# Selecting embedding rows on TensorE: two float32r matmuls on halves of a table, or one fp32 matmul on the whole table

## The chip, the core and the metric

The kernel runs on one core of a Trainium2 chip. What counts is the device time of one execution in microseconds (us), as the median of several runs. The profile is of one further execution.

## The reference

The model is the interaction part and the top of a recommendation network. For each of 2048 samples one row of 128 numbers is read from each of 26 tables by an index; all 27 vectors (26 rows and the dense features) are multiplied with each other in pairs, and the result goes through three layers.

```python
e = jnp.stack([tbl_0[ids[:, 0]], ..., tbl_25[ids[:, 25]]], axis=1)      # (2048, 26, 128)
sd = jnp.einsum('bfd,bd->bf', e, dense)
ss = jnp.einsum('bfd,bgd->bfg', e, e)
z = jnp.concatenate([dense, sd, ss[:, iu, ju]], axis=1)                 # iu, ju: pairs above the diagonal
h = jnp.concatenate([z, dense], axis=1)                                 # 128 + 351 + 128 = 607
h = jnp.maximum(h @ W_top1 + b_top1, 0.0)                               # 512
h = jnp.maximum(h @ W_top2 + b_top2, 0.0)                               # 256
y = h @ W_top3                                                          # 1
```

All is fp32. Twelve tables have 1000 rows; the others have 1250, 12500 or 125000.

## The kernel before

The samples are 16 tiles of 128; two tiles are a unit of 256. Rows come in two ways.

**Gathered tables.** For 17 of the 26 tables GpSimd starts an indirect DMA for each tile (line 365), which writes 128 rows into one of `ROWS_RING` = 40 buffers. TensorE transposes them in lots of four (line 556) into `turned`, and ScalarE copies each lot into `eT` (line 468), where the features of a tile lie with the 128 numbers on the partitions.

**Selected tables.** Nine tables of 1000 rows (`CHOICE`) are kept in SBUF, row r on partition r // 8 in cell r % 8, so on 125 partitions with 8 cells. For a unit the 256 indices of a table are spread over all partitions (`load_spread`, line 257). VectorE compares them with the row number that each partition holds in a cell (`make_part`, line 386), which gives a matrix of ones and zeros of 128 x 256 for each cell; four cells are a part, and `PARTS_RING` = 3 parts have buffers. TensorE multiplies the cell of the table by that matrix and adds up the eight cells in PSUM (`select`, lines 543 and 545): what comes out is the selected rows, already transposed. ScalarE copies them into `eT` (line 478). The type float32r is used for this: each table is split at the start into an upper part, which ScalarE writes by a cast (`upper_part`, line 455), and the rest, which VectorE writes by a subtraction (`lower_part`, line 392), and each cell takes one matmul with either. The tables land in pieces of `eT` and `gram`, which are not in use yet, by two transfers each (112 and 13 partitions, lines 267 and 268).

**The rest.** `multiply` (line 574) makes the products of four samples at a time, `copy_products` (line 497 on ScalarE, line 402 on VectorE) brings them into `gram`, `store` writes them to DRAM (line 283) and `bring_back` reads them with the pairs on the partitions (line 292). `layer` runs the three layers (lines 591, 596, 602, 607), with VectorE adding biases (lines 415 and 418).

**The order** is written out by hand. Unit 0 is selected ahead of the loop, with five lots of tile 0 between the tables (`EARLY_LOTS`). Then come 16 steps of 8 slots. Step s multiplies tile s - 1 in slots 0 and 2, transposes the lots of tile s, selects a share of unit (s + 1) // 2, and runs one piece of the layers of tile s - 2 in each slot. Selection thus runs through steps 1 to 14. Steps 15 and 16 have none, and the layers of the last tile stand behind step 16. SP's queue carries the spreads, stores, returns and all loads, in program order. Comparisons wait for `parts_used`, so VectorE runs at most three parts ahead of TensorE. GpSimd waits for a row buffer to be transposed, and the semaphores of its transfers allow three tiles.

Of the kernel before, what the change touches and what calls it, by code (L numbers as in the profile page):

```python
# [9 lines left out]
F32R = mybir.dt.float32r  # L10
# [23 lines left out]
CHOICE = [25, 24, 23, 22, 20, 18, 13, 12, 7]  # L34
PER_UNIT = [9] * 8
# [3 lines left out]
CP = SELECTED_ROWS // CELLS  # L39
# [28 lines left out]
ROWS_RING = 40  # L68
ET_RING = 4
IDS_RING = 4  # L70
PARTS_RING = 3
# [82 lines left out]
def dlrm_tower(nc, xT_in, ids_rows, ids_cols, tables, W_top1, b_top1, W_top2, b_top2, W_top3, out):  # L154
    N1, N2 = W_top1.shape[1], W_top2.shape[1]
    assert N1 == L1 * P and N2 == L2 * P and W_top1.shape[0] == 2 * P + PAIRS
    assert all(tables[t].shape[0] == SELECTED_ROWS == CP * CELLS for t in CHOICE)
# [3 lines left out]
    with ExitStack() as ctx:  # L161
# [6 lines left out]
        def sem(name):  # L168
            return ctx.enter_context(nc.semaphore(name))
# [6 lines left out]
        table_hi = sb("table_hi", [P, NS, CELLS, P], F32R)  # L176
        table_lo = sb("table_lo", [P, NS, CELLS, P], F32R)
        rows = sb("rows", [P, ROWS_RING, P])
        onehot = sb("onehot", [P, PARTS_RING, PART, UNIT], F32R)
# [15 lines left out]

        raws = [flat[:, k * CELLS * P:(k + 1) * CELLS * P] for flat, count in (
                    (eT[:, 2:4, :, :, :].rearrange("p t q i f -> p (t q i f)"), 6),
                    (gram[:, :, :, :, :].rearrange("p b i g q -> p (b i g q)"), 3)) for k in range(count)]
        RAWS = len(raws)
# [9 lines left out]
        raw_in = [sem(f"raw_in{k}") for k in range(NS)]  # L209
# [6 lines left out]
        table_hi_ready = sem("table_hi_ready")  # L216
        table_lo_ready = sem("table_lo_ready")
        w1d_ready = sem("w1d_ready")
        landed = [[sem(f"landed{i}_{n}") for n in range(NL)] for i in range(3)]
# [31 lines left out]
        def _(sp):  # L251
# [9 lines left out]
            def load_table(k):  # L261
                if k >= RAWS:
                    sp.wait_ge(table_hi_ready, k - RAWS + 1)
                    sp.wait_ge(table_lo_ready, k - RAWS + 1)
                raw = raws[k % RAWS]
                flat = tables[CHOICE[k]].rearrange("(p c) d -> p (c d)", p=CP)
                sp.dma_start(raw[0:112, :], flat[0:112, :]).then_inc(raw_in[k], 16)
                sp.dma_start(raw[112:CP, :], flat[112:CP, :]).then_inc(raw_in[k], 16)

# [35 lines left out]
            load_x(0)  # L305
            for k in range(3, NS):
                load_table(k)
                if k + 1 < PER_UNIT[0]:
                    load_spread(0, k + 1)
            load_x(1)  # L310
            for k in range(3):
# [11 lines left out]
                         allow_slow_non_contiguous=True).then_inc(w_in, 16)  # L323
            load_x(2)
# [24 lines left out]
        @block.gpsimd  # L349
        def _(pool):  # L350
            nc.gpsimd.iota(row_int[:, :], pattern=[[1, CELLS]], base=0, channel_multiplier=CELLS)\
              .then_inc(row_int_ready, 1)
            nc.gpsimd.memset(ident[:, :], 0.0).then_inc(ident_clear, 1)
            pool.wait_ge(ident_clear, 1)
            nc.gpsimd.affine_select(out=ident[:, :], in_=ident[:, :], compare_op=ALU.not_equal, fill=1.0,
                                    base=0, pattern=[[-1, P]], channel_multiplier=1).then_inc(ident_ready, 1)
            pool.wait_ge(ids_in, 16)
            for T in range(TILES):
                for n, lot in enumerate(lots(T)):
                    for f in lot:  # L360
                        at = FIRST_ROW[T] + f - 1
                        if at >= ROWS_RING:

                            pool.wait_ge(lots_turned, LOT_OF_ROW[at - ROWS_RING] + 1)
                        nc.gpsimd.indirect_dma_start(  # L365
                            out=rows[:, at % ROWS_RING, :], out_offset=None, in_=tables[TABLE_OF[f]],
                            in_offset=bass.IndirectOffsetOnAxis(
                                ap=ids[:, T, TABLE_OF[f]:TABLE_OF[f] + 1], axis=0),
                        ).then_inc(landed[T % 3][n], 16)

        @block.vector
        def _(dve):
# [16 lines left out]

            def lower_part(k):  # L390
                dve.wait_ge(table_hi_ready, k + 1)
                nc.vector.tensor_tensor(table_lo[0:CP, k, :, :].rearrange("p c d -> p (c d)"),
                                        raws[k % RAWS][0:CP, :],
                                        table_hi[0:CP, k, :, :].rearrange("p c d -> p (c d)").bitcast(F32),
                                        ALU.subtract).then_inc(table_lo_ready, 1)
# [27 lines left out]
            for k in range(NS):  # L423
                lower_part(k)
                if k < PER_UNIT[0]:
                    make_part(0, 2 * k)
                    make_part(0, 2 * k + 1)
# [24 lines left out]
        def _(act):  # L452
            def upper_part(k):
                act.wait_ge(raw_in[k], 32)
                nc.scalar.copy(table_hi[0:CP, k, :, :].rearrange("p c d -> p (c d)"), raws[k % RAWS][0:CP, :])\
                  .then_inc(table_hi_ready, 1)

# [32 lines left out]
            def copy_products(T, m):  # L490
                at = T * BATCHES + m
                if T == 0 and m == 0:
                    act.wait_ge(table_lo_ready, NS)
                if m < 2 and T >= 2:
                    act.wait_ge(gram_stored[T % 2], stored(T - 2))
                act.wait_ge(products_ready, at + 1)
                nc.scalar.copy(  # L497
                    gram[0:USED, T % 2, :, :, m * BATCH:(m + 1) * BATCH].rearrange("p i g k -> p k (i g)"),
                    product[m % 2][0:USED, 0:BATCH * PAIR * COLS].rearrange("p (k c) -> p k c", k=BATCH))\
                  .then_inc(products_out[1], 1)  # L500

            upper_part(0)
            upper_part(1)
            for k in range(PER_UNIT[0]):
                if k + 2 < NS:
                    upper_part(k + 2)
                copy_chosen(0, k)
                if k in EARLY_LOTS:
                    copy_lot(0, EARLY_LOTS[k])
# [17 lines left out]
        def _(pe):  # L527
            def select(u, cells):

                for q in cells:  # L530
# [3 lines left out]
                    if c == 0:  # L534
                        if k >= max(PER_UNIT[:u], default=0):
                            pe.wait_ge(table_hi_ready, k + 1)
                            pe.wait_ge(table_lo_ready, k + 1)
                        if i >= 2:
                            pe.wait_ge(chosen_out, i - 1)
                    if q % PART == 0:  # L540
                        pe.wait_ge(parts_made, at + 1)
                    hot = onehot[0:CP, at % PARTS_RING, q % PART, :]
                    nc.tensor.matmul(chosen_ps[i % 2][:, 0:UNIT], table_hi[0:CP, k, c, :], hot,  # L543
                                     start=(c == 0), stop=False)
                    last = nc.tensor.matmul(chosen_ps[i % 2][:, 0:UNIT], table_lo[0:CP, k, c, :], hot,  # L545
                                            start=False, stop=(c == CELLS - 1))
# [3 lines left out]
            def transpose_lot(T, n):  # L550
                L, lot = FIRST_LOT[T] + n, lots(T)[n]
                pe.wait_ge(landed[T % 3][n], 16 * sum(len(lots(t)[n]) for t in range(T % 3, T + 1, 3) if n < len(lots(t))))
# [86 lines left out]
EARLY_LOTS = {1: 0, 3: 1, 4: 2, 6: 3, 7: 4}  # L639
# [23 lines left out]
```

## Time and profile before

| what | value |
|---|---|
| median of 3 runs | 377.62 us (377.48 to 379.87) |
| the profiled execution | 380.66 us |
| span of its records | 378.9 us |
| TensorE busy | 339.5 us, 90% of the span |
| GpSimd busy | 261.5 us, 69% |
| VectorE busy | 223.9 us, 59% |
| ScalarE busy | 152.3 us, 40% |
| mean granted TensorE clock | 0.977 of full speed |

In the profile PE is TensorE and PEld its weight loads, which run beside its matmuls; DVE is VectorE, ACT ScalarE, POOL GpSimd and SP the engine that starts most transfers. L543 is line 543 of the kernel. The ends of matmuls are modelled, so the distance from one start to the next tells more than a length. Overlapping instructions count once in busy time.

### The profile page before, as it was taken

What the parts mean: (1) busy time and instruction counts of PE and PEld (TensorE: products, weight loads), DVE (VectorE), ACT (ScalarE), POOL (GpSimd) and SP (SyncE); (2) the same over time, 40 slices, a digit from 0 to 9 for tenths busy, and PEclk for the clock granted to TensorE, in tenths of its full rate; (3) what the DMA queues carried; (4) which work ended last, traced back from release to release, by engine and by line L of the source; (5) the groups of instructions that cost most, each with busy time, mean ns of one, the idle gap of its engine ahead of it and who ended that gap; (6) DMA issues with size and microseconds to landing.
All of it is one profiled execution on the core that took longest, in us unless ns stands there. A gap on an engine that the chain in (4) does not pass through costs nothing.

```text
span 378.9 us, 10475 instructions
## 1 busy us (share of the span) xinstructions
PE 339.5 (90%) x4312; PEld 327.8 (87%) x4312; DVE 223.9 (59%) x705; ACT 152.3 (40%) x228; POOL 261.5 (69%) x279
## 2 busy tenths in 40 slices
PE   2776798899999999999999999999999989978856
PEld 1665698899999999999999999999998989967856
DVE  1999867455765756664756575576556476531312
ACT  2355465325353544445452625353434424331100
POOL 5777777777777777777777777777777777774000
PEclk9999999899999999999999999999999999996988
DMA  7999786455535654465545454565454542524110
GB/s 181 223 233 226 186 204 130 112 104 107 119 99 111 135 103 118 102 122 116 117 100 118 107 126 93 112 129 109 107 107 110 106 118 55 112 59 91 27 34 1
DMA packets 75924, 44.22 MB, mean 117 GB/s; under 512 B 53298, under 2 KB 69794, under 8 KB 75878
## 3 DMA queue, kind: packets, MB, share of 16 engines
q1 hardware_dynamic: 67174, 25.72, 32.3%
q0 software_dynamic: 8704, 17.84, 19.7%
q8 instruction: 34, 0.56, 0.6%
q14 instruction: 12, 0.10, 0.1%
HBM read 37.78 MB, written 5.76 MB: 115 GB/s over the span
## 4 chain that ended last, share of the span: by engine, by line
PE 57%; POOL 15%; DMA 11%; issue 6%; SPq 5%; DVE 3%; ACT 2%; POOLq 0%; ACTq 0%
POOL rows L365 15%; PE chosen_ps L543 11%; PE chosen_ps L545 11%; PE product L574 10%; PE layer_ps L596 9%; PE turned L556 7%; PE layer_ps L602 6%; PE layer_ps L591 3%; DMA gram<-in_tbl 3%; DMA rows<-in_tbl,ids 3%; DMA eT<-in_tbl 3%; SPq L283 2%; DMA gram_dram<-gram 2%; DVE onehot L386 2%; DMA pairs<-gram_dram 2%
## 5 line engine op out<-in xcount | busy, mean ns | idle before, releaser
L365 POOL DMA_INDIRECT rows<-in_tbl,ids x272 | 260.7, 958 | 84.5 <-issue 76.8
L386 DVE TENSOR_SCALAR onehot<-ids_spread,row_of 128x256 fp32r<-128x256 int32 x576 | 179.1, 378 | 15.3 <-PE chosen_ps L545 14.0
L543 PE MATMUL chosen_ps<-onehot,table_hi 125*128 125x256 f32 x576 | 153.0, 301 | 15.9 <-DVE onehot L386 15.9
L545 PE MATMUL chosen_ps<-onehot,table_lo 125*128 125x256 f32 x576 | 143.8, 285 | 0.0
L543 PEld LDWEIGHTS chosen_ps<-onehot,table_hi 125*128 125x128 f32 x576 | 110.9, 193 | 19.6 <-issue 9.9
L545 PEld LDWEIGHTS chosen_ps<-onehot,table_lo 125*128 125x128 f32 x576 | 111.2, 193 | 0.0
L468 ACT COPY eT<-turned 128x512 f32<-128x512 f32 (+1 forms) x80 | 51.4, 643 | 76.4 <-PE turned L556 74.7
L497 ACT COPY gram<-product 118x416 f32<-118x416 f32 x58 | 50.2, 913 | 60.5 <-PE product L574 58.1
L415 DVE TENSOR_SCALAR h1T<-layer_ps,b 128x128 f32<-128x128 f32 x64 | 22.5, 351 | 86.5 <-PE layer_ps L596 83.7
L478 ACT COPY eT<-chosen_ps 128x256 f32<-128x256 f32 x72 | 46.0, 638 | 43.9 <-PE chosen_ps L545 43.6
L596 PE MATMUL layer_ps<-pairs,w1p 117*128 117x128 f32 x384 | 57.2, 288 | 5.8 <-DMA pairs<-gram_dram 5.8
L574 PE MATMUL product<-eT 128*54 128x52 f32 x2048 | 58.9, 216 | 1.5 <-ACT eT L486 1.3
L574 PEld LDWEIGHTS product<-eT 128*54 128x54 f32 x2048 | 54.9, 132 | 4.0 <-issue 1.5
L596 PEld LDWEIGHTS layer_ps<-pairs,w1p 117*128 117x128 f32 x384 | 51.6, 204 | 6.2 <-DMA pairs<-gram_dram 6.2
L556 PE MATMUL turned<-ident,rows 128*128 128x128 f32 x272 | 46.3, 287 | 5.9 <-DMA rows<-in_tbl,ids 5.8
L556 PEld LDWEIGHTS turned<-ident,rows 128*128 128x128 f32 x272 | 31.4, 145 | 9.0 <-DMA rows<-in_tbl,ids 7.3
L602 PE MATMUL layer_ps<-h1T,w 128*128 128x128 f32 x256 | 33.9, 277 | 1.1 <-DVE h1T L415 1.1
L602 PEld LDWEIGHTS layer_ps<-h1T,w 128*128 128x128 f32 x256 | 31.7, 194 | 1.4 <-DVE h1T L415 1.4
L418 DVE TENSOR_SCALAR h2T<-layer_ps,b 128x128 f32<-128x128 f32 x32 | 11.2, 349 | 30.1 <-PE layer_ps L602 29.9
L591 PE MATMUL layer_ps<-xT,w1d 128*128 128x128 f32 x128 | 26.1, 287 | 0.0
L591 PEld LDWEIGHTS layer_ps<-xT,w1d 128*128 128x128 f32 x128 | 21.1, 203 | 0.1
L607 PEld LDWEIGHTS layer_ps<-w,h2T 128*128 128x128 f32 x64 | 8.4, 191 | 7.0 <-DVE h2T L418 7.0
(20 smaller groups left out, 49.5 us busy)
## 6 DMA issues: line engine op xcount, KB each, us to landing
ids_spread<-in_ids_rows SPq DMA_DIRECT2D x72, 128.0 KB
gram_dram<-gram SPq DMA_DIRECT2D x64, 87.8 KB
rows<-in_tbl,ids POOLq DMA_INDIRECT x272, 3.3
eT<-in_tbl SPq DMA_DIRECT2D x6, 448.0 KB
pairs<-gram_dram SPq DMA_DIRECT2D x32, 58.5 KB
gram<-in_tbl SPq DMA_DIRECT2D x3, 448.0 KB
xT<-in_xT SPq DMA_DIRECT2D x8, 128.0 KB, 6.2
pairs<-gram_dram SPq DMA_DIRECT2D x16, 45.5 KB
```

Of the source, the lines that this page charges most:

```text
L365: nc.gpsimd.indirect_dma_start(out=rows[:, at % ROWS_RING, :], out_offset=None, in_=tables[TABLE_OF[f]], in_offset=bass.IndirectOffsetOnAx ...
L386: made = nc.vector.tensor_scalar(onehot[:, at % PARTS_RING, j, :], ids_spread[:, i % IDS_RING, :], row_of[:, c:c + 1], None, ALU.is_equal)
L468: nc.scalar.copy(eT[:, T % ET_RING, :, :, f0:f0 + k].rearrange("p q i f -> p i q f"), turned[L % 2][:, 0:k, :].rearrange("p f (i q) -> p i ...
L478: nc.scalar.copy(eT[:, t:t + 2, :, :, FIELDS - 1 - k].rearrange("p t q i -> p t i q"), chosen_ps[i % 2][:, 0:UNIT].rearrange("p (t i q) -> ...
L497: nc.scalar.copy(gram[0:USED, T % 2, :, :, m * BATCH:(m + 1) * BATCH].rearrange("p i g k -> p k (i g)"), product[m % 2][0:USED, 0:BATCH * ...
L543: nc.tensor.matmul(chosen_ps[i % 2][:, 0:UNIT], table_hi[0:CP, k, c, :], hot, start=(c == 0), stop=False)
L545: last = nc.tensor.matmul(chosen_ps[i % 2][:, 0:UNIT], table_lo[0:CP, k, c, :], hot, start=False, stop=(c == CELLS - 1))
L556: last = nc.tensor.transpose(turned[L % 2][:, k, :], rows[:, (FIRST_ROW[T] + f - 1) % ROWS_RING, :], ident[:, :])
L574: last = nc.tensor.matmul(product[m % 2][half * HALF:half * HALF + PAIR * FIELDS, k * PAIR * COLS:(k + 1) * PAIR * COLS], eT[:, T % ET_RIN ...
L591: nc.tensor.matmul(bank[:, 0:P], w1d[:, p * P:(p + 1) * P], xT[:, u % X_RING, first:first + P], start=True, stop=False)
L596: last = nc.tensor.matmul(bank[:, 0:P], w1p[0:PC, c, p * P:(p + 1) * P], pairs[0:PC, u % 2, c, first:first + P], start=False, stop=(c == C ...
L602: last = nc.tensor.matmul(bank[:, 0:P], w2[:, c, (p - L1) * P:(p - L1 + 1) * P], h1T[:, c, first:first + P], start=(c == 0), stop=(c == L1 ...
```

## The change

The split into two parts goes. A table is loaded once, straight into the place from which TensorE reads it, and each cell takes one matmul of plain fp32 types with a comparison matrix of fp32. `upper_part`, `lower_part`, their semaphores and the landing places are gone. The tables are laid out on the host with 1024 rows (24 of zeros), so that a cell has 128 partitions and a table is one transfer. A tenth table can be selected: units 0 to 2 select nine, units 3 to 7 ten, and the tiles of those gather 16 tables rather than 17. The ring of gathered rows has 64 buffers and the semaphores allow five tiles; the comparisons have four parts. On SP's queue the features of unit 0 are loaded after the tables, and the tenth table after the weights. The lots of tile 0 stand behind other tables of unit 0.

```diff
-F32R = mybir.dt.float32r
...
-CHOICE = [25, 24, 23, 22, 20, 18, 13, 12, 7]
-PER_UNIT = [9] * 8
+CHOICE = [25, 24, 23, 22, 20, 18, 13, 12, 7, 6]
+PER_UNIT = [9, 9, 9, 10, 10, 10, 10, 10]
 NS = len(CHOICE)
 SELECTED_ROWS = 1000
 CELLS = 8
-CP = SELECTED_ROWS // CELLS
+PADDED_ROWS = P * CELLS
...
-ROWS_RING = 40
+ROWS_RING = 64
+TILES_AHEAD = 5
 ET_RING = 4
 IDS_RING = 4
-PARTS_RING = 3
+PARTS_RING = 4
...
-        table_hi = sb("table_hi", [P, NS, CELLS, P], F32R)
-        table_lo = sb("table_lo", [P, NS, CELLS, P], F32R)
+        table = sb("table", [P, NS, CELLS, P])
         rows = sb("rows", [P, ROWS_RING, P])
-        onehot = sb("onehot", [P, PARTS_RING, PART, UNIT], F32R)
+        onehot = sb("onehot", [P, PARTS_RING, PART, UNIT])
...
-        landed = [[sem(f"landed{i}_{n}") for n in range(NL)] for i in range(3)]
+        landed = [[sem(f"landed{i}_{n}") for n in range(NL)] for i in range(TILES_AHEAD)]
...
             def load_table(k):
-                if k >= RAWS:
-                    sp.wait_ge(table_hi_ready, k - RAWS + 1)
-                    sp.wait_ge(table_lo_ready, k - RAWS + 1)
-                raw = raws[k % RAWS]
-                flat = tables[CHOICE[k]].rearrange("(p c) d -> p (c d)", p=CP)
-                sp.dma_start(raw[0:112, :], flat[0:112, :]).then_inc(raw_in[k], 16)
-                sp.dma_start(raw[112:CP, :], flat[112:CP, :]).then_inc(raw_in[k], 16)
+                sp.dma_start(table[:, k, :, :], tables[CHOICE[k]].rearrange("(p c) d -> p c d", p=P))\
+                  .then_inc(table_in[k], 16)
...
             load_table(2)
-            load_x(0)
-            for k in range(3, NS):
+            for k in range(3, PER_UNIT[0]):
                 load_table(k)
                 if k + 1 < PER_UNIT[0]:
                     load_spread(0, k + 1)
+            load_x(0)
             load_x(1)
...
+            for k in range(PER_UNIT[0], NS):
+                load_table(k)
             load_x(2)
             load_x(3)
...
-            for k in range(NS):
-                lower_part(k)
-                if k < PER_UNIT[0]:
-                    make_part(0, 2 * k)
-                    make_part(0, 2 * k + 1)
+            for h in range(TABLE_PARTS * PER_UNIT[0]):
+                make_part(0, h)
...
-            upper_part(0)
-            upper_part(1)
             for k in range(PER_UNIT[0]):
-                if k + 2 < NS:
-                    upper_part(k + 2)
                 copy_chosen(0, k)
...
                         if k >= max(PER_UNIT[:u], default=0):
-                            pe.wait_ge(table_hi_ready, k + 1)
-                            pe.wait_ge(table_lo_ready, k + 1)
+                            pe.wait_ge(table_in[k], 16)
...
-                    hot = onehot[0:CP, at % PARTS_RING, q % PART, :]
-                    nc.tensor.matmul(chosen_ps[i % 2][:, 0:UNIT], table_hi[0:CP, k, c, :], hot,
-                                     start=(c == 0), stop=False)
-                    last = nc.tensor.matmul(chosen_ps[i % 2][:, 0:UNIT], table_lo[0:CP, k, c, :], hot,
-                                            start=False, stop=(c == CELLS - 1))
+                    hot = onehot[:, at % PARTS_RING, q % PART, :]
+                    last = nc.tensor.matmul(chosen_ps[i % 2][:, 0:UNIT], table[:, k, c, :], hot,
+                                            start=(c == 0), stop=(c == CELLS - 1))
...
-EARLY_LOTS = {1: 0, 3: 1, 4: 2, 6: 3, 7: 4}
+EARLY_LOTS = {1: 0, 3: 1, 5: 2, 7: 3, 8: 4}
...
+    for t in CHOICE:
+        assert named[f"tbl_{t}"].shape[0] == SELECTED_ROWS
+        named[f"tbl_{t}"] = np.pad(named[f"tbl_{t}"], ((0, PADDED_ROWS - SELECTED_ROWS), (0, 0)))
```

What is not shown are `transpose_lot`, which counts its landings over `TILES_AHEAD` in place of 3, and the removed definitions of `upper_part`, `lower_part`, `raws` and their semaphores.

## Rows read from the trace of the kernel before

**Rows 1.** The page, part 1: busy time of each engine, its share, its instructions.
```profile
PE 339.5 (90%) x4312; PEld 327.8 (87%) x4312; DVE 223.9 (59%) x705; ACT 152.3 (40%) x228; POOL 261.5 (69%) x279
```

**Rows 2.** The page, part 5: line, engine, operation, count | busy us, mean ns | idle.
```profile
L365 POOL DMA_INDIRECT rows<-in_tbl,ids x272 | 260.7, 958 | 84.5 <-issue 76.8
...
L543 PE MATMUL chosen_ps<-onehot,table_hi 125*128 125x256 f32 x576 | 153.0, 301 | 15.9 <-DVE onehot L386 15.9
...
L596 PE MATMUL layer_ps<-pairs,w1p 117*128 117x128 f32 x384 | 57.2, 288 | 5.8 <-DMA pairs<-gram_dram 5.8
...
L556 PE MATMUL turned<-ident,rows 128*128 128x128 f32 x272 | 46.3, 287 | 5.9 <-DMA rows<-in_tbl,ids 5.8
```

**Rows 3.** Busy time by stretch; columns in the first line, PEclk 1.00 is 2.4 GHz.
```profile
core 0: us, PE busy (x) PEld busy (x) DVE busy (x) ACT busy (x) POOL busy (x), PEclk, DMA share, GB/s
45.13:84.53 39.40, 36.46 (x486) 35.29 (x486) 23.14 (x74) 18.38 (x28) 29.96 (x32) 0.96 0.64 144
84.53:125.25 40.72, 40.19 (x540) 39.52 (x539) 25.66 (x87) 18.37 (x28) 30.80 (x33) 1.00 0.52 111
...
247.42:289.20 41.78, 40.57 (x539) 39.55 (x538) 25.25 (x86) 18.34 (x28) 31.60 (x33) 1.00 0.52 111
289.20:332.40 43.20, 40.98 (x540) 39.66 (x540) 26.55 (x87) 17.05 (x26) 32.80 (x35) 1.00 0.42 98
332.40:351.52 19.12, 14.84 (x198) 13.95 (x197) 4.04 (x9) 4.86 (x7) 11.05 (x12) 0.82 0.33 74
351.52:378.90 27.38, 19.45 (x233) 18.34 (x232) 6.50 (x17) 1.78 (x2) 0.00 (x0) 0.88 0.12 21
```

**Rows 4.** Timeline of TensorE in unit 3: start us, length us, instruction.
```profile
156.79 0.28 PE L543 MATMUL chosen_ps<-onehot,table_hi 125*128 125x256 f32 x1
156.91 0.29 PE L545 MATMUL chosen_ps<-onehot,table_lo 125*128 125x256 f32 x1
```

**Rows 5.** Timeline of the end: weight loads, then VectorE on their results.
```profile
373.61 1.86 PEld L602 LDWEIGHTS layer_ps<-h1T,w 128*128 128x128 f32 x16 [0.70 <-DVE h1T L415]
...
376.17 0.52 PEld L607 LDWEIGHTS layer_ps<-w,h2T 128*128 128x128 f32 x4 [0.70 <-DVE h2T L418]
...
375.70 0.35 DVE L418 TENSOR_SCALAR h2T<-layer_ps,b 128x128 f32<-128x128 f32 x1 [0.54 <-PE layer_ps L602]
376.81 0.16 DVE L421 COPY y_all<-layer_ps 128x1 f32<-128x1 f32 x1 [0.76 <-PE layer_ps L607]
```

**Rows 6.** Timeline of TensorE near the end: first records of two layer pieces.
```profile
369.77 0.64 PE L591 MATMUL layer_ps<-xT,w1d 128*128 128x128 f32 x2
...
371.48 0.63 PE L591 MATMUL layer_ps<-xT,w1d 128*128 128x128 f32 x2
```

**Rows 7.** Busy time by stretch, columns as in rows 3: one piece near the end.
```profile
369.77:371.48 1.71, 1.71 (x9) 1.71 (x9) 0.35 (x1) 0.00 (x0) 0.00 (x0) 0.50 0.00 0
```

**Rows 8.** Timeline of the start: ScalarE, VectorE, then TensorE.
```profile
7.28 1.04 ACT L455 CAST table_hi<-eT 125x1024 fp32r<-125x1024 f32 x1 [5.26 <-DMA eT<-in_tbl]
...
36.91 1.05 ACT L455 CAST table_hi<-gram 125x1024 fp32r<-125x1024 f32 x1 [1.26 <-DMA gram<-in_tbl]
...
9.58 2.52 DVE L386 TENSOR_SCALAR onehot<-ids_spread,row_of 128x256 fp32r<-128x256 int32 x8
...
10.99 0.55 PE L543 MATMUL chosen_ps<-onehot,table_hi 125*128 125x256 f32 x1 [7.41 <-DVE onehot L386]
...
14.12 0.35 PE L543 MATMUL chosen_ps<-onehot,table_hi 125*128 125x256 f32 x1
```

**Rows 9.** Timeline of TensorE: three places where it waits, in brackets for whom.
```profile
45.13 1.81 PE L574 MATMUL product<-eT 128*54 128x52 f32 x64 [1.28 <-ACT eT L486]
...
67.47 0.94 PE L596 MATMUL layer_ps<-pairs,w1p 117*128 117x128 f32 x6 [2.40 <-DMA pairs<-gram_dram]
...
342.62 1.12 PE L556 MATMUL turned<-ident,rows 128*128 128x128 f32 x4 [3.71 <-DMA rows<-in_tbl,ids]
```

More of the change, by code:

```diff
@@ L156, in dlrm_tower @@
     assert N1 == L1 * P and N2 == L2 * P and W_top1.shape[0] == 2 * P + PAIRS
-    assert all(tables[t].shape[0] == SELECTED_ROWS == CP * CELLS for t in CHOICE)
+    assert all(tables[t].shape[0] == PADDED_ROWS for t in CHOICE)
     out_v = out.rearrange("(p t) o -> p (t o)", p=P)
@@ L192, in dlrm_tower @@
         y_all = sb("y_all", [P, TILES])
[L196 to L199, printed above, removed]
         w1x = h1T[:, :, :].rearrange("p c s -> p (c s)").rearrange("p (h n) -> p h n", h=2)
@@ L208, in dlrm_tower @@
         spread_in = [sem(f"spread_in{i}") for i in range(IDS_RING)]
-        raw_in = [sem(f"raw_in{k}") for k in range(NS)]
+        table_in = [sem(f"table_in{k}") for k in range(NS)]
         x_in = [sem(f"x_in{i}") for i in range(X_RING)]
@@ L215, in dlrm_tower @@
         row_of_ready = sem("row_of_ready")
-        table_hi_ready = sem("table_hi_ready")
-        table_lo_ready = sem("table_lo_ready")
         w1d_ready = sem("w1d_ready")
-        landed = [[sem(f"landed{i}_{n}") for n in range(NL)] for i in range(3)]
+        landed = [[sem(f"landed{i}_{n}") for n in range(NL)] for i in range(TILES_AHEAD)]
         lots_turned = sem("lots_turned")
@@ L368, in _ @@
                                 ap=ids[:, T, TABLE_OF[f]:TABLE_OF[f] + 1], axis=0),
-                        ).then_inc(landed[T % 3][n], 16)
+                        ).then_inc(landed[T % TILES_AHEAD][n], 16)
         @block.vector
@@ L388, in make_part @@
                 made.then_inc(parts_made, 1)
[L390 to L395, printed above, removed]
             def copy_products(T, m):
@@ L452, in _ @@
         def _(act):
[L453 to L456, printed above, removed]
             def free(T):
@@ L491, in copy_products @@
                 at = T * BATCHES + m
-                if T == 0 and m == 0:
-                    act.wait_ge(table_lo_ready, NS)
                 if m < 2 and T >= 2:
@@ L551, in transpose_lot @@
                 L, lot = FIRST_LOT[T] + n, lots(T)[n]
-                pe.wait_ge(landed[T % 3][n], 16 * sum(len(lots(t)[n]) for t in range(T % 3, T + 1, 3) if n < len(lots(t))))
+                pe.wait_ge(landed[T % TILES_AHEAD][n], 16 * sum(len(lots(t)[n]) for t in range(T % TILES_AHEAD, T + 1, TILES_AHEAD) if n < len(lots(t))))
                 if L >= 2:
```

## The prediction

> **What bounds the kernel now.** I began with the page's first part, then went to a table of stretches cut where the products of every second tile begin, and then to the timeline of TensorE inside one stretch. The page gives TensorE 90% of the span [rows 1]. The stretches say why that share is the bound: in the one from 84.53 to 125.25 us TensorE is busy 40.19 of 40.72 us at full clock (2.4 GHz), VectorE 25.66, ScalarE 18.37 [rows 3]. That stretch is one unit of two tiles; the three after it repeat it within 0.01 us. GpSimd, with 33 gathers started in it, comes next: a gather is 0.96 us busy plus 0.31 us of issue (84.5 us of idle over 272) [rows 2], so 34 of them need some 42 us. The last units (41.78 and 43.20 us) are therefore longer, and TensorE stands 3.71 us for a gather at 342.62 [rows 3, 9]. Before 45 us another thing rules: a table is cast, subtracted and only then compared on VectorE, and the last cast starts at 36.91 [rows 8].
>
> So the question is what a selected table costs on TensorE before and after.
>
> **The old selection.** One cell (a sum over 125 rows for 256 samples) is two float32r matmuls, and each is one record: 8 units x 9 tables x 8 cells = 576, the count of line 543 [rows 2]. They start 0.12 us apart [rows 4], so a cell costs 0.24 us.
>
> **The new selection: one matmul in the source, two in the trace.** This is the step on which everything hangs. Line 596 is called 16 x 4 x 3 = 192 times and has 384 records; line 556, a transpose, is called 272 times and has 272 [rows 2]. So a plain fp32 matmul is issued as two instructions, each with its own weight load. A cell after the change is again two instructions: the count is not what changes.
>
> What does one of them cost with 256 moving columns? No fp32 row has more than 128. Line 602 puts out 16 of them (128 columns) with its weight loads 1.86 us in all, so at most 0.116 us apart [rows 5]. That alone says nothing of columns, since the weight load of 128 columns could be what takes that time. Two readings separate the two. First, the end of the kernel has fp32 matmuls with 128 moving columns (line 602) and with 1 (line 607), same weights in size. From the end of the last weight load to VectorE's start on the result: 375.70 - (373.61 + 1.86) = 0.23 us with 128 columns, 376.81 - (376.17 + 0.52) = 0.12 us with one [rows 5]. The 127 columns more cost 0.11 us; at 2.4 GHz that is 254 to 264 cycles, two per column. Second, a layer piece of eight fp32 instructions takes 371.48 - 369.77 = 1.71 us at a granted clock of 0.50 (1.2 GHz): 0.214 each, 256 cycles for 128 columns [rows 6, 7], which two cycles a column explain (a weight load of that length would too, so this only agrees). A float32r matmul passes 256 columns in its 0.12 us, one cycle each [rows 4]. So an fp32 instruction streams a column in two cycles, and a cell will take 2 x 256 x 2 / 2.4 GHz = 0.427 us and a few ns between instructions. The ends: 0.427 with none; and the 13 ns that float32r shows above its 107 ns of streaming [rows 4] twice, 0.453. I take 5 ns each, which is what the fp32 line leaves above 107 ns (its 16 loads have 15 distances and one length in 1.86 us, so a distance of some 0.112), so 0.437, because it is the same kind of instruction. The weight load should stay hidden: fp32 instructions of line 602, each with a load, already come at the pace of one stream alone.
>
> On these passes the Trainium skill, in "FP8 and Floating Point Precision", TensorE Precision Notes, says true FP32 takes four passes through the array, an estimate of 4 x 256 / 2.4 = 427 ns here; the trace agrees by its 0.11 us for 127 columns in one of two instructions.
>
> **The sum, stretch by stretch** (each against its row in [rows 3]).
> Start: today the first select is at 10.99, after the cast, the subtraction and the comparison; table 0 has landed when the cast starts at 7.28 [rows 8]. Nothing is between table and matmul any more, and the comparisons of the first tables need no table, so TensorE starts at about 7.3. It then needs 72 x 0.437 = 31.5 us, 17 transposes at 0.11 (1.9), half a microsecond of changes between lines, and 1.6 us because the first 3.2 us of selecting run at half the pace (14 starts from 10.99 to 14.12, 0.22 us each against 0.12 [rows 4, 8]; the profile records no lower clock there, but the pace is that of 1.2 GHz): 42.8. With the copies behind it (1.3 us) products start at 44.1 in place of 45.13 [rows 9]: -1.0. VectorE is not in the way: eight comparisons take 2.52 us [rows 8], TensorE 3.5 per table. Nor are the tables: even if they landed only when they do now (the ninth by 36.91), the last would be selected by about 41 to 43. The casts and subtractions that go (18 of them, a good microsecond each) are worth nothing beyond this: they were the old limit here and TensorE takes over at almost the same pace.
> Unit 1 (39.40 us, nine tables): +72 x (0.437 - 0.240) = +14.2; the wait of 2.40 us for returned pairs at 67.47 [rows 9] goes, as step 1 is longer and the store begins as early; so does most of the half-clocked stretch behind it (clock 0.96 over the unit, about 1.7 us): +10.1.
> Unit 2 (nine tables): +14.2.
> Units 3, 4, 5 (ten tables): 80 x 0.437 - 72 x 0.240 - two transposes of 0.11 = +17.4 each, +52.2; these become 58.1 us.
> Units 6 and 7, today 41.78 and 43.20, go to the same 58.1: +16.3 and +14.9.
> Step 15 (19.12 us): no gather is late any more. GpSimd has 262 gathers, at 1.27 us some 333 us, while TensorE gets there at about 440. The 3.71 us of wait and the time lost at a mean clock of 0.82 (some 2.9) go: -6.6.
> The last stretch (27.38 us, store, return and the last layers) has no select: 0.
> Total -1.0 + 10.1 + 14.2 + 52.2 + 16.3 + 14.9 - 6.6 = +100.1, span 479.0. The profiled execution lay 1.8 us above its span and 3.0 above the median of the runs, so I forecast 378.9 + 100.1 + 1.8 - 3.0 = 477.8, say **478 us**.
>
> **Edits costed at nothing.** The ring of 64 rows and five tiles of semaphores let GpSimd run further ahead, of something that is no longer late. Ten tables save ten gathers of 1.27 us on an engine with some 17 us to spare in a unit. The transfer of x for unit 0 goes behind nine tables and the spreads on SP's queue, some 20 us later; its reader comes at 43. If it came late, products would wait for it, a few us once. The tenth table's transfer stands before x of units 2 and 3 and the first store on that queue, which waits for products anyway. One transfer for a table where there were two saves SP a half microsecond of issue that nobody waits for. The fourth buffer of comparisons has VectorE two tables ahead; its comparisons write fp32 where they wrote float32r, the same bytes, so I keep 0.315 us. Were it double, 80 x 0.63 = 50 us would still be under the 58 of a unit, and only the start would grow, 5.0 against 3.5 us a table: +14.
>
> **Rivals.**
> *One cycle per column.* If an fp32 instruction streamed like float32r, a cell would cost 0.24 as before. The start would then go at VectorE's or the tables' pace (-10), unit 1 would lose its wait (-2), units 3 to 5 gain 8 x 0.24 - 0.22 = 1.7 each (+5), the ends lose gathers' waits (-4): span about 368, 367 us by the runs, faster. For it: the equal count of instructions, and equal paces of 0.11 to 0.12 in the trace. Against it: the first reading above all [rows 5]. It decides as soon as a cell costs less than about 0.25 us. The Trainium skill's "TensorE: Matmul & The Clock Gate", Back-to-back issue gap, gives N / 2.4 + 2.5 ns without naming a type, an estimate of 2 x 109 ns for this cell; the trace's 0.11 us for 127 columns speaks against its use for fp32. Chance 0.05.
> *The weight load not hidden.* Then an instruction is 0.213 + 0.112, a cell 0.65, and 616 cells bring 131 us more: about 610. Against it stands the pace of [rows 5]. Chance 0.02.
> *The start or the middle waits* for late tables, doubled comparisons or copies between slots: 14 us more at the start, or 2 us in each of 7 units, 492. Nothing in [rows 3] shows an engine near 58 us. Chance 0.08.
> *As forecast*, with a cell of 0.427 to 0.453 (-6 and +10 us over 616 cells) and 4 us of doubt on the start and the waits that go: 0.85, from 468 to 490.
>
> **How the numbers follow.** The first rival is the only one on the other side. The range runs from 466 to 492, which leaves out rather less than 2 in 10. About 1% is what a measurement of this kernel can tell from no change; faster 0.04, within it 0.01, slower 0.95.
>
> **What would show it.** Right: 1232 records on the selection line, about 0.22 us apart; ten-table units of about 58 us with GpSimd idle for a third of them; full clock through the middle; the first select at 7 to 8 us and the first products near 44. Wrong: records 0.12 us apart (first rival) or 0.32 (second), or TensorE's busy share well under 95% in the middle (third).

## The result and the profile after

The changed kernel takes 478.02 us (median of 4 runs, 476.88 to 478.09) against 378.62 us for the kernel before (4 runs): 1.2618 times as long, interval 1.2582 to 1.2655. The forecast was 478, in a range from 466 to 492.

The page of the changed kernel begins with busy times; below them stand the clock by fortieths of the span, the chain that ended last (the work, followed back from the last instruction), and the groups of the gathers, the selection and the comparisons.

```profile
span 476.3 us, 10611 instructions
...
PE 457.0 (96%) x4382; PEld 417.0 (88%) x4382; DVE 223.0 (47%) x736; ACT 143.1 (30%) x214; POOL 251.0 (53%) x269
...
PEclk9999999999999999999999999999999999999997
...
PE 94%; DMA 2%; SPq 1%; DVE 1%; issue 1%; ACT 0%
PE chosen_ps L512 56%; PE product L541 11%; PE layer_ps L563 10%; PE turned L523 7%; PE layer_ps L569 6%; PE layer_ps L558 3%; PE layer_ps L574 1%; DMA pairs<-gram_dram 1%; DMA table<-in_tbl 1%; SPq L281 1%; DVE h2T L402 1%; DVE h1T L399 0%; ACT eT L454 0%; ACT eT L462 0%; SPq L251 0%
...
L356 POOL DMA_INDIRECT rows<-in_tbl,ids x262 | 250.3, 955 | 97.9 <-issue 74.4
L512 PE MATMUL chosen_ps<-onehot,table 128*128 128x256 f32 x1232 | 284.1, 382 | 3.3 <-DMA table<-in_tbl 3.3
...
L377 DVE TENSOR_SCALAR onehot<-ids_spread,row_of 128x256 f32<-128x256 int32 x616 | 187.4, 371 | 42.3 <-PE chosen_ps L512 38.1
```

TensorE is now 94% of the chain that ended last, and the one selection line 56%. That line is written once for each of 616 cells and has 1232 records: two instructions for one matmul, as lines 596 and 556 had told [rows 2]. One matmul in the source instead of two has left two records a cell, as before. The only wait of TensorE for anything in this line is the first one, for table 0.

The next view is the table of stretches, cut as in [rows 3]; the columns are the same.

```profile
44.03:92.87 48.84, 48.30 (x487) 43.41 (x487) 20.58 (x66) 18.29 (x28) 37.08 (x39) 1.00 0.53 123
92.87:147.40 54.53, 53.99 (x539) 49.67 (x538) 25.57 (x87) 18.41 (x28) 41.30 (x44) 1.00 0.43 98
147.40:205.27 57.87, 57.34 (x554) 52.60 (x553) 28.54 (x95) 18.64 (x28) 43.85 (x47) 1.00 0.45 98
205.27:263.03 57.76, 57.23 (x553) 52.48 (x553) 28.50 (x95) 18.26 (x27) 43.74 (x47) 1.00 0.44 97
...
378.55:436.30 57.75, 57.22 (x553) 52.48 (x552) 26.51 (x94) 16.99 (x25) 0.00 (x0) 1.00 0.16 34
436.30:449.08 12.78, 11.71 (x198) 11.13 (x197) 4.03 (x9) 4.48 (x6) 0.00 (x0) 1.00 0.20 32
449.08:476.30 27.22, 19.07 (x233) 17.78 (x232) 6.43 (x17) 1.77 (x2) 0.00 (x0) 0.87 0.14 27
```

In each unit TensorE is busy for all but 0.54 us. In unit 7 (378.55 on) GpSimd has nothing left to do. The pace of a selection record is read from the timeline of TensorE (start, length, instruction):

```profile
6.91 9.68 PE L512 MATMUL chosen_ps<-onehot,table 128*128 128x256 f32 x32 [3.32 <-DMA table<-in_tbl]
...
16.86 7.07 PE L512 MATMUL chosen_ps<-onehot,table 128*128 128x256 f32 x32
...
44.03 1.81 PE L541 MATMUL product<-eT 128*54 128x52 f32 x64 [1.40 <-ACT eT L462]
...
200.58 2.76 PE L512 MATMUL chosen_ps<-onehot,table 128*128 128x256 f32 x12
```

Twelve records from 200.58 take 2.76 us, the last some 0.38 of it: (2.76 - 0.38) / 11 = 0.216 us from start to start. A cell costs 0.432 us.

### The profile page after: what moved, and what is told of

The parts are those of the page before. It is cut to its first block, busy times and chain, and to the rows that moved or that the text cites. A ratio compares the mean times of both kernels' runs of the same rounds, so it can differ in the third digit from the quotient of the medians.

```text
span 476.3 us, 10611 instructions
## 1 busy us (share of the span) xinstructions
PE 457.0 (96%) x4382; PEld 417.0 (88%) x4382; DVE 223.0 (47%) x736; ACT 143.1 (30%) x214; POOL 251.0 (53%) x269
## 4 chain that ended last, share of the span: by engine, by line
PE 94%; DMA 2%; SPq 1%; DVE 1%; issue 1%; ACT 0%
PE chosen_ps L512 56%; PE product L541 11%; PE layer_ps L563 10%; PE turned L523 7%; PE layer_ps L569 6%; PE layer_ps L558 3%; PE layer_ps L574 1%; DMA pairs<-gram_dram 1%; DMA table<-in_tbl 1%; SPq L281 1%; DVE h2T L402 1%; DVE h1T L399 0%; ACT eT L454 0%; ACT eT L462 0%; SPq L251 0%
## 5 line engine op out<-in xcount | busy, mean ns | idle before, releaser
L356 POOL DMA_INDIRECT rows<-in_tbl,ids x262 | 250.3, 955 | 97.9 <-issue 74.4
L512 PE MATMUL chosen_ps<-onehot,table 128*128 128x256 f32 x1232 | 284.1, 382 | 3.3 <-DMA table<-in_tbl 3.3
L512 PEld LDWEIGHTS chosen_ps<-onehot,table 128*128 128x128 f32 x1232 | 228.9, 192 | 31.1 <-DMA table<-in_tbl 3.7
L377 DVE TENSOR_SCALAR onehot<-ids_spread,row_of 128x256 f32<-128x256 int32 x616 | 187.4, 371 | 42.3 <-PE chosen_ps L512 38.1
L454 ACT COPY eT<-chosen_ps 128x256 f32<-128x256 f32 x77 | 48.6, 631 | 181.5 <-PE chosen_ps L512 181.5
L444 ACT COPY eT<-turned 128x512 f32<-128x512 f32 (+1 forms) x70 | 46.8, 669 | 62.1 <-PE turned L523 55.2
L523 PE MATMUL turned<-ident,rows 128*128 128x128 f32 x262 | 41.8, 279 | 0.0
L558 PEld LDWEIGHTS layer_ps<-xT,w1d 128*128 128x128 f32 x128 | 24.0, 195 | 2.7
L574 PE MATMUL layer_ps<-w,h2T 128*128 128x1 f32 x64 | 8.8, 241 | 5.4 <-DVE h2T L402 5.4
L386 DVE COPY gram<-product 118x416 f32<-118x416 f32 x6 | 5.3, 880 | 8.9 <-PE product L541 8.9
```

What stands on the lines that cost most here:

```text
L356: nc.gpsimd.indirect_dma_start(out=rows[:, at % ROWS_RING, :], out_offset=None, in_=tables[TABLE_OF[f]], in_offset=bass.IndirectOffsetOnAx ...
L377: made = nc.vector.tensor_scalar(onehot[:, at % PARTS_RING, j, :], ids_spread[:, i % IDS_RING, :], row_of[:, c:c + 1], None, ALU.is_equal)
L444: nc.scalar.copy(eT[:, T % ET_RING, :, :, f0:f0 + k].rearrange("p q i f -> p i q f"), turned[L % 2][:, 0:k, :].rearrange("p f (i q) -> p i ...
L454: nc.scalar.copy(eT[:, t:t + 2, :, :, FIELDS - 1 - k].rearrange("p t q i -> p t i q"), chosen_ps[i % 2][:, 0:UNIT].rearrange("p (t i q) -> ...
L512: last = nc.tensor.matmul(chosen_ps[i % 2][:, 0:UNIT], table[:, k, c, :], hot, start=(c == 0), stop=(c == CELLS - 1))
L523: last = nc.tensor.transpose(turned[L % 2][:, k, :], rows[:, (FIRST_ROW[T] + f - 1) % ROWS_RING, :], ident[:, :])
```

## The experiments

**Nine tables in every unit.** One part undone: the tenth table is gathered again.

```diff
-CHOICE = [25, 24, 23, 22, 20, 18, 13, 12, 7, 6]
-PER_UNIT = [9, 9, 9, 10, 10, 10, 10, 10]
+CHOICE = [25, 24, 23, 22, 20, 18, 13, 12, 7]
+PER_UNIT = [9] * 8
```

> The changed kernel, but with nine selected tables in every unit (the tenth is gathered again). Theory: a cell costs 2 x 0.216 = 0.432 us on TensorE, which sets the pace, so five units lose 8 x 0.432 us of selecting and get back two transposes of 0.11 us: 3.2 us each, 16 us in all, 478 to about 462 us; GpSimd's ten gathers more (272 x 1.27 = 345 us) change nothing, as TensorE gets to the last tile at about 420. Rival: the tenth table pays for itself by the gathers that it saves; then 478 or more.

Measured 460.15 us, 1.2187 times the kernel before (1.2144 to 1.2231). One unit of it, in the table of stretches:

```profile
146.90:201.45 54.55, 54.01 (x539) 49.62 (x539) 25.22 (x87) 18.44 (x28) 41.43 (x44) 1.00 0.43 98
```

Some 462 us were expected. A unit is 54.5 us where ten tables made it 57.8, 3.2 us less, five times. So 18 of the 99 us lost come from taking the tenth table at this price (3.2 x 5 = 16, and most of the rest in the last stretch, which was 25.9 us in this profile and 27.2 in that of the change), and 82 us come without it. The saved gathers pay nothing, as GpSimd was not what TensorE waited for.

**Fewer columns.** The question on which the forecast hung, put directly: the same kernel, with fewer moving columns in seven of eight cells (a part of the selection is left out).

```diff
-                    hot = onehot[:, at % PARTS_RING, q % PART, :]
-                    last = nc.tensor.matmul(chosen_ps[i % 2][:, 0:UNIT], table[:, k, c, :], hot,
+                    cols = (256, 192, 192, 128, 128, 64, 64, 192)[c]
+                    hot = onehot[:, at % PARTS_RING, q % PART, 0:cols]
+                    last = nc.tensor.matmul(chosen_ps[i % 2][:, 0:cols], table[:, k, c, :], hot,
```

> The changed kernel with fewer moving columns in most cells of a table: 256, 192, 192, 128, 128, 64, 64, 192 for cells 0 to 7 (so part of the selection is left out). Theory: an fp32 instruction streams a column in two cycles and its weight load hides behind the stream: records 0.216 us apart at 256 columns, 0.163 at 192, 0.11 at 128, and no less than 0.11 at 64, where the weight load of 128 columns is what is left. A table takes 2.31 in place of 3.46 us, 77 tables 89 us less: about 390 us. Rival, the 0.216 us is fixed for this kind of instruction, whatever its columns: 0.216 everywhere, 478 us. Rival, one cycle a column and a slow load: the pace would not fall between 256 and 192.

Measured 391.84 us (one run). The groups of its selection line by shape, a ten-table unit, and starts from the timeline, of TensorE's matmuls and then of its weight loads:

```profile
L513 PE MATMUL chosen_ps<-onehot,table 128*128 128x192 f32 x462 | 109.5, 337 | 0.0
L513 PE MATMUL chosen_ps<-onehot,table 128*128 128x128 f32 x308 | 47.8, 276 | 0.0
L513 PE MATMUL chosen_ps<-onehot,table 128*128 128x256 f32 x154 | 46.5, 384 | 3.3 <-DMA table<-in_tbl 3.3
L513 PE MATMUL chosen_ps<-onehot,table 128*128 128x64 f32 x308 | 43.9, 262 | 0.0
...
211.29:257.50 46.21, 45.67 (x554) 44.49 (x553) 28.08 (x95) 18.24 (x27) 35.02 (x37) 1.00 0.45 109
...
184.64 0.49 PE L513 MATMUL chosen_ps<-onehot,table 128*128 128x192 f32 x2
185.29 0.38 PE L513 MATMUL chosen_ps<-onehot,table 128*128 128x128 f32 x2
...
181.66 0.38 PE L513 MATMUL chosen_ps<-onehot,table 128*128 128x128 f32 x2
182.11 0.45 PE L513 MATMUL chosen_ps<-onehot,table 128*128 128x64 f32 x3
...
182.11 0.30 PEld L513 LDWEIGHTS chosen_ps<-onehot,table 128*128 128x128 f32 x2
182.56 0.19 PEld L513 LDWEIGHTS chosen_ps<-onehot,table 128*128 128x128 f32 x1
```

The lengths fall by 47 and 61 ns for the first two cuts of 64 columns (64 columns are 53 ns at two cycles each and 27 at one), and by 14 for the last. The paces from start to start tell more. Four records of 192 columns start between 184.64 and 185.29, 0.163 us each, and four of 128 between 181.66 and 182.11, 0.111 each; with 256 columns it is 0.216 still. With 64 columns the matmuls start unevenly, but their four weight loads, from 182.11 to 182.56, come 0.11 apart again. So an fp32 instruction pays for columns down to 128, two cycles each, and at 64 for its weight load of 128 columns. With these paces a table costs 2 x (0.216 + 3 x 0.163 + 2 x 0.111 + 2 x 0.111) = 2.30 us, ten of them 11.6 less than ten of 3.46; 57.76 - 11.6 = 46.2, which is the unit that was measured. Both rivals fall.

**Four of the edits costed at nothing, undone together.** These are the longer ring of rows, the semaphores for five tiles, the fourth part of comparisons and the later transfer of x.

```diff
-ROWS_RING = 64
-TILES_AHEAD = 5
-PARTS_RING = 4
+ROWS_RING = 40
+TILES_AHEAD = 3
+PARTS_RING = 3
...
             load_table(2)
+            load_x(0)
             for k in range(3, PER_UNIT[0]):
...
-            load_x(0)
             load_x(1)
```

> The changed kernel with the edits that were costed at nothing undone: 40 row buffers, three tiles of landing semaphores, three parts of comparisons, the features of unit 0 loaded early. Theory: TensorE is never short of any of them, 478 us within 2. Rival: TensorE is kept at 96% busy only by the longer rings; then 482 us or more, with waits for comparisons or rows in front of its records.

Measured 477.48 us, 1.2635 times the kernel before (1.2592 to 1.2679), the same as the change. Its ten-table unit:

```profile
205.40:263.35 57.95, 57.42 (x553) 52.33 (x552) 27.53 (x95) 18.25 (x27) 30.47 (x33) 1.00 0.36 81
```

The unit is 0.2 us longer and TensorE as busy. GpSimd starts 33 gathers in it where the longer ring let it start 47 at that point: it runs ahead, and nothing comes of it.

**Ten tables alone, at the old price.** The kernel before with `CHOICE` and `PER_UNIT` of the change, the halves in float32r, and 29 row buffers.

```diff
-CHOICE = [25, 24, 23, 22, 20, 18, 13, 12, 7]
-PER_UNIT = [9] * 8
+CHOICE = [25, 24, 23, 22, 20, 18, 13, 12, 7, 6]
+PER_UNIT = [9, 9, 9, 10, 10, 10, 10, 10]
...
-ROWS_RING = 40
+ROWS_RING = 29
```

> The kernel before with one part of the change alone: ten selected tables from the fourth unit on, still by two float32r matmuls (29 row buffers, since the tenth table's halves need the space). Theory: a tenth table at 0.24 us a cell costs 1.7 us a unit; units 3 to 5 get longer by that (+5), units 6 and 7 and step 15 lose their waits for gathers (-4), and the start has one more split (+1): 378 to 382 us, close to before. So what the change lost lies in the type of the matmul. Rival: a tenth table is dear whatever its type (10 us or more).

Measured 384.41 us, 1.0179 times the kernel before (1.0143 to 1.0215): a miss by 2 us, though far from the change. Ten tables at the old price cost some 6 us of the 99, and the rival (10 us or more) falls. A unit is 44.20 us, 3.5 above the 40.72 of [rows 3] where 1.7 was expected. The stretch, and TensorE's records in it that begin after a wait for comparisons:

```profile
188.80:233.00 44.20, 42.64 (x553) 41.36 (x553) 27.71 (x95) 18.32 (x27) 33.52 (x36) 1.00 0.51 111
...
203.16 0.38 PE L543 MATMUL chosen_ps<-onehot,table_hi 125*128 125x256 f32 x1 [0.26 <-DVE onehot L386]
...
222.30 0.39 PE L543 MATMUL chosen_ps<-onehot,table_hi 125*128 125x256 f32 x1 [0.55 <-DVE onehot L386]
...
230.15 0.39 PE L543 MATMUL chosen_ps<-onehot,table_hi 125*128 125x256 f32 x1 [0.21 <-DVE onehot L386]
```

With three parts of comparisons and a fast cell, TensorE runs out of them three times in a unit, which it does not with nine tables. By starts these places cost 1.5 us together. The experiment with four parts, below, tests this.

**One float32r matmul.** The changed kernel with the upper parts alone (three parts and 29 row buffers, for space).

```diff
-                    last = nc.tensor.matmul(chosen_ps[i % 2][:, 0:UNIT], table[:, k, c, :], hot,
+                    last = nc.tensor.matmul(chosen_ps[i % 2][:, 0:UNIT], table_hi[:, k, c, :], hot,
                                             start=(c == 0), stop=(c == CELLS - 1))
```

> The changed kernel with the upper parts of the tables in float32r and one float32r matmul for a cell (the lower parts are left out of the sum, so the selected rows are rounded; the split itself still runs; 29 row buffers and three parts). Theory: 616 records of the selection 0.12 us apart, a quarter of the cycles of plain fp32; a ten-table unit would need TensorE for 33 us, less than the 32 gathers of 1.27 us, so GpSimd sets the pace: the last rows land at about 335 us and the kernel takes 366 to 374. Rival: what sets 0.432 us for a cell is not the type but the shape (128 weights x 256 columns): 0.2 us or more for a record.

Measured 365.84 us (one run), just under the 366 to 374 expected. Its selection group, ten of its records in the timeline, and a unit:

```profile
L561 PE MATMUL chosen_ps<-onehot,table_hi 128*128 128x256 f32 x616 | 114.3, 319 | 30.0 <-DVE onehot L384 30.0
...
181.41 1.43 PE L561 MATMUL chosen_ps<-onehot,table_hi 128*128 128x256 f32 x10
...
197.40:237.20 39.80, 34.17 (x473) 31.96 (x472) 27.84 (x95) 18.41 (x27) 30.26 (x32) 1.00 0.52 117
```

The same shape, weights and columns give one record a cell, some 0.12 us apart, against two of 0.216: the type alone makes the factor of 3.6. The 128 rows that a cell has since the change have no part in it: on 125 rows a float32r matmul comes at 0.12 us as well [rows 4]. With that, TensorE has 5.6 us to spare in a unit and GpSimd's 32 gathers (30.3 us busy and 0.3 of issue each, 39.9) fill it. TensorE's own waits in this unit are 2.8 us for comparisons and 2.2 us for gathered rows.

**Earlier comparisons.** From here on the question is whether anything beats the kernel before. Its start is VectorE's; this only reorders it.

```diff
-            for k in range(NS):
+            make_part(0, 0)
+            make_part(0, 1)
+            for k in range(NS):
                 lower_part(k)
-                if k < PER_UNIT[0]:
-                    make_part(0, 2 * k)
-                    make_part(0, 2 * k + 1)
+                for h in (2 * k + 1, 2 * k + 2):
+                    if 1 < h < TABLE_PARTS * PER_UNIT[0]:
+                        make_part(0, h)
```

> The kernel before with one reordering on VectorE: the comparisons of the first table are made before the first subtraction, and later ones a part ahead. Theory: VectorE sets the pace of the start (3.8 us a table) and begins some 3 us earlier, so the first products start at about 42 in place of 45; but the last rows are gathered at the same time as before (272 gathers end at about 343 us), so nearly all of it is given back as waits for rows at the end: 376 to 379 us, not to be told from before. Rival: the gain stays, 374 or less.

Measured 378.68 us, 1.0017 times the kernel before (0.9986 to 1.0048): no difference. In its timeline the products start 1.7 us earlier than in [rows 9], where 3 were expected, and TensorE still waits for the last gathered rows:

```profile
43.45 1.81 PE L576 MATMUL product<-eT 128*54 128x52 f32 x64 [1.27 <-ACT eT L488]
...
341.09 1.11 PE L558 MATMUL turned<-ident,rows 128*128 128x128 f32 x4 [2.82 <-DMA rows<-in_tbl,ids]
```

GpSimd has the same 272 gathers to issue, and the wait for them remains. How much of the 1.7 us is given back can't be told from runs that spread from 375.2 to 380.2 us; none of it is seen in their median.

**The same, with ten tables in the last three units** (29 row buffers, three parts).

```diff
-CHOICE = [25, 24, 23, 22, 20, 18, 13, 12, 7]
-PER_UNIT = [9] * 8
+CHOICE = [25, 24, 23, 22, 20, 18, 13, 12, 7, 6]
+PER_UNIT = [9, 9, 9, 9, 9, 10, 10, 10]
...
-ROWS_RING = 40
+ROWS_RING = 29
```

> The same reordering, and ten selected tables in the last three units by two float32r matmuls (six gathers fewer, 29 row buffers). Theory: the tenth table costs 1.7 us of TensorE in three units, and takes 7.6 us off GpSimd, so that neither the start's gain nor the old waits (1, 2.4 and 3.7 us, and a half-clocked stretch behind the last) are lost: products of step 15 start at about 330 us, 369 to 373 us in all, faster than before by some 2%. Rival: VectorE's subtraction for the tenth table in the start, or the shorter ring of rows, eats it: 376 or more.

Measured 378.56 us, 1.0026 times the kernel before (1.0005 to 1.0047). A miss: the three units were 44.1 to 44.7 us long, some 3.5 us above a unit of nine tables as in the kernel with ten tables alone, where a tenth table should cost 1.7.

**And with four parts** (21 row buffers).

```diff
-ROWS_RING = 29
-PARTS_RING = 3
+ROWS_RING = 21
+PARTS_RING = 4
```

> The reordered kernel with ten tables in the last three units again, but with four parts of comparisons in place of three (and 21 row buffers, for space). In the kernel with ten tables alone, three places in a unit wait for comparisons, 1.5 us in all. Theory: the fourth part takes these waits away, a ten-table unit comes down from 44.2 to some 42.5 us, 373 to 376 us in all. Rival: 21 row buffers hold GpSimd back (a tile needs 16 or 17), gathers come late, and it is 378 or more.

Measured 374.4 us, 0.9917 times the kernel before (0.9891 to 0.9943), as expected. Its last two ten-table units, one of which is shown, come to the length that a tenth table at 0.24 us a cell gives:

```profile
290.60:333.00 42.40, 41.86 (x555) 41.20 (x554) 28.77 (x94) 17.23 (x25) 32.29 (x34) 1.00 0.51 103
```

In these two TensorE no longer waits for comparisons, so the missing 1.7 us a unit were those waits and what they cost around them. The rival shows in the units ahead of them, of 42.96 us (nine tables) and 44.08 us (ten), where TensorE waits 1.9 and 1.3 us for gathered rows. This version beats both kernels with all the arithmetic of the old one, the kernel before by just under 1%.

**One float32r matmul and twelve tables.** The kernel before without lower parts, with all tables of 1000 rows selected and four parts of comparisons.

```diff
-CHOICE = [25, 24, 23, 22, 20, 18, 13, 12, 7]
-PER_UNIT = [9] * 8
+CHOICE = [25, 24, 23, 22, 20, 18, 13, 12, 7, 6, 2, 0]
+PER_UNIT = [9] + [12] * 7
...
-PARTS_RING = 3
+PARTS_RING = 4
...
-                    nc.tensor.matmul(chosen_ps[i % 2][:, 0:UNIT], table_hi[0:CP, k, c, :], hot,
-                                     start=(c == 0), stop=False)
-                    last = nc.tensor.matmul(chosen_ps[i % 2][:, 0:UNIT], table_lo[0:CP, k, c, :], hot,
-                                            start=False, stop=(c == CELLS - 1))
+                    last = nc.tensor.matmul(chosen_ps[i % 2][:, 0:UNIT], table_hi[0:CP, k, c, :], hot,
+                                            start=(c == 0), stop=(c == CELLS - 1))
```

> The kernel before with one float32r matmul for a cell (the lower parts and their subtraction are left out, so the selected rows are rounded by float32r) and all twelve tables of 1000 rows selected from the second unit on, four parts of comparisons. Theory: a cell costs 0.12 us on TensorE, so a twelve-table unit needs 34 us of it, 28 gathers of 1.27 us are 35.6 us on GpSimd and 96 comparisons with the layers 36 us on VectorE: three engines nearly even, some 37 us a unit in place of 40.7, 230 gathers done at about 295 us; with a start bound by the landing of the tables (products at about 36 us): 330 to 346 us, faster than both kernels by 10%. Rival: VectorE's comparisons, now the longest work and in one order with the layers' copies, make a unit 40 us or more; then 355 or more.

Measured 366.49 us, 0.9702 times the kernel before (0.9665 to 0.9739): faster than both kernels, than the one before by 3% in place of 10%, and at the price of rounded rows. The rival had the units (40.4 to 42.6 us but for the last) and a part of the reason. A unit, what TensorE and SP waited for most from 195 to 240 us (sum, times, longest), and SP's queue from 218 us on (start, length), where `gram_dram<-gram` is the store and `pairs<-gram_dram` the return:

```profile
211.00:251.40 40.40, 36.55 (x487) 35.01 (x486) 33.03 (x111) 18.91 (x29) 30.65 (x33) 0.96 0.60 123
...
PE layer_ps L580 <- DMA pairs<-gram_dram: 5.6, 2, 3.3
...
PE chosen_ps L529 <- DVE onehot L383: 1.1, 3, 0.6
...
SPq L255 <- DVE onehot L383: 21.0, 9, 5.6
...
218.49 3.52 SPq L280 DMA_DIRECT2D gram_dram<-gram  x4
222.06 8.13 SPq L255 DMA_DIRECT2D ids_spread<-in_ids_rows  x5
230.29 3.71 SPq L289 DMA_DIRECT2D pairs<-gram_dram  x4
```

TensorE stands 5.6 us for the pairs that return from DRAM and only 1.1 for comparisons. But comparisons have a part in the late return as well: five spreads stand between the store and the return on SP's queue, a spread waits until VectorE has compared an earlier table (21.0 us of such waits from 195 to 240), and the return goes out at 230.29, right behind the last of the five. In the chain of work that ended last in these 45 us the comparisons have 44.7%, the way back from DRAM 16.4%. A queue with the return ahead of those spreads was not tried, so how much each is worth stays open.

## Why the prediction was right

The step that decided held: a plain fp32 matmul is two instructions that stream a column in two cycles each. It was read from 0.11 us between the ends of two lines with 128 and 1 columns [rows 5], and the experiment with fewer columns found the same slope in the selection itself. With one float32r matmul in the same place a cell cost 0.12 us, so the type is what costs.

The span goes up by 97.4 us (378.9 to 476.3) where 100.1 were forecast. That the time itself, 478.02 us, came out at the 478 that was forecast is luck: the forecast was 2.7 us too high in the span, and took 1.2 us off it (+1.8 and -3.0, as the profiled execution of the kernel before lay 3.0 above the median of its runs), where after the change 1.7 had to be added. The two errors, of 2.7 and 2.9 us, cancel. Point by point, forecast and measured, the latter from the stretches of both kernels:

| stretch | forecast | measured |
|---|---|---|
| start (first products 45.13 to 44.03) | -1.0 | -1.1 |
| unit 1 (39.40 to 48.84) | +10.1 | +9.4 |
| unit 2 (40.72 to 54.53) | +14.2 | +13.8 |
| units 3 to 5 (40.72 to 57.87, 57.76, 57.76) | +52.2 | +51.2 |
| unit 6 (41.78 to 57.76) | +16.3 | +16.0 |
| unit 7 (43.20 to 57.75) | +14.9 | +14.6 |
| step 15 (19.12 to 12.78) | -6.6 | -6.3 |
| last stretch (27.38 to 27.22) | 0 | -0.2 |

- **The cell.** 0.432 us, not 0.437: between two of these instructions lie 2.7 ns and not the 5 taken from line 602. Over 616 cells that is some 3 us, as much as the whole difference. The 5 ns belonged to instructions whose weight load takes as long as their stream (0.111 us even with 64 columns, of which the stream is 0.053); with 256 columns the load is well hidden.
- **The start.** The first select came at 6.91, as soon as table 0 had landed (forecast 7.3). The slow stretch at its head cost more than forecast: the first 32 records take 9.68 us, the next 7.07, so 2.6 and not 1.6. The half pace of [rows 8], 3.1 us long, was taken over unchanged; here it lasted some 5 us. The earlier start and the cheaper cell, 0.4 us each, made up for most of it.
- **The waits that go.** Those of unit 1 and step 15 went as forecast, and the clock stands at 1.00 through the middle; only the last stretch, with the return from DRAM in it, still has a half-clocked part (0.87).
- **The edits at nothing.** Four of them were nothing: 477.48 us with them undone against 478.02. The comparisons did not double (187.4 us for 616, 0.304 each). The places of the other transfers were not tried alone, but TensorE waits for no x and for no table after the first.
- **A sign that did not come.** GpSimd was to be idle for a third of a ten-table unit. In units 3 and 4 it starts 47 gathers with hardly a pause, since the longer ring lets it run ahead, and then has none left in unit 7. Only with the old ring is it as forecast (30.47 us busy and 33 times 0.3 of issue in 57.95).
- **The sums.** 34 gathers of 1.27 us are 43.1 us and not 42, which is nearly what unit 7 took before (43.20). And 478 + 10 + 4 is 492, not the 490 given for *As forecast*. Neither moves the forecast.
- **The rivals.** One cycle a column would have shown a pace of 0.11 us; it was 0.216. A load that is not hidden would have shown 0.32. With late tables or doubled comparisons TensorE would have waited; it is busy for 99% of each unit. The issue gap of the Trainium skill's "TensorE: Matmul & The Clock Gate" (Back-to-back issue gap), N / 2.4 + 2.5 ns, is an estimate of 0.109 us for 256 columns. The measured 0.216 speaks against it for fp32, though the 2.7 ns between one stream and the next are near its 2.5. The Trainium skill's "FP8 and Floating Point Precision" (TensorE Precision Notes) has four passes for true FP32, an estimate of 0.427 us for 256 columns; the measured 0.432 us agrees.

What was costed for the tenth table held at both prices, but only where comparisons do not run out: 3.2 us a unit in fp32, 1.7 us in float32r with four parts, and 3.5 in float32r with three. That a fourth part is worth nothing was right for the change, and would have been wrong for a faster cell.

## What to carry to other kernels

Count instructions and cycles per column in the trace before a matmul is called one pass: a single fp32 matmul cost 0.432 us where two float32r ones cost 0.24. Two lines with weights of the same size and different column counts, compared from the end of the weight load to the reader's start, tell a price that no row of the right shape shows. A forecast that hits to a fraction of a microsecond has to be checked term by term, since errors in it can cancel. And a buffer that is worth nothing while one engine is slow can be what limits the next version.

## What the runs showed of the hardware that was not expected

With 64 moving columns an fp32 instruction costs as much as with 128 (0.111 us), as was expected before that run but not in the prediction: cutting 128 columns to 64 saves nothing with 128 columns of weights. A float32r instruction with 256 columns comes every 0.12 us, 13 ns above its stream, while an fp32 one of the same shape lies 2.7 ns above its own, twice as long. At the start of the selection TensorE ran for some 5 us at half its later pace (0.427 us from record to record, then 0.216). One float32r matmul for a cell gave no less than 365.84 us, as GpSimd then went from gather to gather with hardly a pause (0.6 us in a unit).
